# Routed layers of a four-layer early-fusion network: two-byte one-hot tables with eight slots innermost, and the owners of tiles computed behind the counts

**Profile.** The page is one execution under the profiler, slowest core; times in us unless marked ns, Lnnn a source line. Parts: engine busy times, 40 slices in busy tenths (PEclk is TensorE's granted clock), DMA queues, the critical chain, the costliest instruction groups (busy, mean ns, idle before and its releaser), DMA issues. The chain is left out here.

```text
span 1821.5 us, 35955 instructions
## 1 busy us (share of the span) xinstructions
PE 1619.2 (89%) x13405; PEld 1136.1 (62%) x13425; DVE 1020.2 (56%) x2819; ACT 749.2 (41%) x1439; POOL 557.3 (31%) x530
## 2 busy tenths in 40 slices
PE   7999689997996799979888877999999998889996
PEld 5677479976775699757645553222224775558886
DVE  2487722225888322258525665888886776942221
ACT  1266123323542111135524544899994553211111
POOL 1231022226001242265101112555553101325543
PEclk9999689997997899979889999999999998989998
DMA  6000445521004455212010114999992004026662
GB/s 227 1 2 2 159 159 182 183 88 44 1 0 163 158 182 182 91 29 76 35 46 1 42 51 138 385 395 370 360 327 103 2 2 151 4 72 187 187 186 35
DMA packets 97448, 228.04 MB, mean 125 GB/s; under 512 B 24298, under 2 KB 55754, under 8 KB 96394
## 3 DMA queue, kind: packets, MB, share of 16 engines
q1 hardware_dynamic: 77527, 206.13, 32.0%
q0 software_dynamic: 19552, 19.63, 4.4%
q10 hardware_dynamic: 210, 0.15, 0.0%
HBM read 198.91 MB, written 26.56 MB: 124 GB/s over the span
## 5 line engine op out<-in xcount | busy, mean ns | idle before, releaser
L2845 ACT ACTIVATE l2s_hidden<-ps,pack_l2f 128x816 f32<-128x816 f32 x256 | 226.8, 937 | 19.0 <-PE ps L2769 9.7
L2864 POOL TENSOR_TENSOR l2s_gated<-l2s_hidden,l2s_whole 128x408 f32<-128x408 f32 x128 | 136.7, 1068 | 104.0 <-PE ps L2777 104.0
L2887 DVE TENSOR_TENSOR l2s_gated<-l2s_hidden,l2s_whole 128x816 f32<-128x816 f32 x128 | 143.4, 1120 | 28.1 <-ACT l2s_hidden L2845 25.1
L2344 POOL DMA_INDIRECT l_xt<-rows_in,l_tokens x66 | 63.2, 957 | 250.8 <-PE ps L2357 193.6
L2385 PE MATMUL ps<-l_down,l_hidden 128*128 x792 | 139.8, 327 | 0.0
L2385 PEld LDWEIGHTS ps<-l_down,l_hidden 128*128 128x128 f32 x792 | 127.3, 190 | 0.4
L131 PE MATMUL ps<-pack_const 128*128 128x512 bf16 x366 | 98.2, 427 | 22.7 <-PEq L165 6.0
L2368 PE MATMUL ps<-l_xtT,l_up 128*128 128x128 f32 x792 | 101.2, 278 | 3.4 <-DVE l_xtT L2620 3.4
L2368 PEld LDWEIGHTS ps<-l_xtT,l_up 128*128 128x128 f32 x792 | 98.2, 194 | 4.5 <-DVE l_xtT L2620 4.5
L2464 ACT ACTIVATE l_hidden<-ps,l_down 128x128 f32<-128x128 f32 x198 | 54.6, 375 | 91.6 <-PE ps L2373 91.6
L3199 POOL DMA_INDIRECT out<-l3c_part,l3c_chosen_place x32 | 57.1, 1785 | 98.6 <-DVE l3c_part L3318 90.0
(11 more groups left out here) (514 smaller groups left out, 3664.0 us busy)
## 6 DMA issues: line engine op xcount, KB each, us to landing
l2s_whole<-g_whole SPq DMA_DIRECT2D x128, 612.0 KB, 7.1
l_up<-in_l_up SPq DMA_DIRECT2D x66, 576.0 KB, 3.8
l3c_wg<-in_l_gate SPq DMA_DIRECT2D x16, 576.0 KB, 4.9
l3c_wu<-in_l_up SPq DMA_DIRECT2D x16, 576.0 KB, 6.5
l3c_wd<-in_l_down SPq DMA_DIRECT2D x16, 576.0 KB, 3.9
slots_out<-l_y SPq DMA_DIRECT2D x66, 96.0 KB, 2.3
l_down<-in_l_down SPq DMA_DIRECT2D x8, 675.0 KB, 7.9
l_down<-in_l_down SPq DMA_DIRECT2D x8, 576.0 KB, 8.0
```

The source lines that it names most:

```text
L2344: pool.indirect_dma_start(xt[:, i % 3, :], None, xs, bass.IndirectOffsetOnAxis(ap=tokens[:, i:i + 1], axis=0))\
L2845: act.activation(hidden[:, p % kept, :, :], ps[:, 0, 2 * (p % 2):2 * (p % 2) + 2, 0:NG], ACT.Gelu_apprx_tanh, bias=w.at("b1")[:, s * MT + ...
L2864: pool.tensor_tensor(gated[:, (4 * n + 1) % ring, :], hidden[:, 2 * n % kept, 1, :], whole[:, n % ahead, 0, :], ALU.mult).then_inc(late_re ...
L2887: dve.tensor_tensor(gated[:, at:at + 2, :], hidden[:, (2 * n + 1) % kept, :, :], whole[:, n % ahead, 1:3, :], ALU.mult).then_inc(gated_rea ...
```

**Starting point.**

| what | value |
|---|---|
| median of 3 runs | 1826.01 us (1823.01 to 1833.23) |
| the profiled execution's own time | 1823.17 us |
| its span | 1821.5 us |
| mean granted clock of TensorE | 0.937 of full speed |
| busy: PE / PEld / DVE | 1619.2 / 1136.1 / 1020.2 us |
| busy: ACT / POOL | 749.2 / 557.3 us |

**Task.**

```python
T = xn.shape[0]                                   # 16 * 102 tokens
logits = xn @ gate_w                              # (T, 8)
top_logits, top_idx = jax.lax.top_k(logits, 2)
top_gates = jax.nn.softmax(top_logits, axis=-1)
gates = jnp.zeros((T, 8)).at[jnp.arange(T)[:, None], top_idx].set(top_gates)
h = gelu(jnp.einsum('td,edh->teh', xn, w1) + b1)  # 192 -> 768
y = jnp.einsum('teh,ehd->ted', h, w2) + b2        # 768 -> 192
return jnp.einsum('ted,te->td', y, gates)
```

**Patch.**

`splitf`, `named` and two new tables are two-byte (BF16). `rows_8` repeats every row number eight times and `sample_8` holds the samples' numbers; GpSimd writes both at the layer's start. The tables' axes are reordered from (column, row) to (block of eight columns, row, column in the block), so that eight columns are innermost; TensorE reads them with a stride of eight elements. The four steps that make `owner` move from behind the tables to right behind `tiles_of`. The filler becomes 10 products instead of 12 and moves ahead of the wait for `tokens_ready`.

```diff
@@ -2216,8 +2216,10 @@
         slotf = m.sb("slotf", [L, B, 2])
         slot = g["slot"]
         split = m.sb("split", [L, 2, B * 2], U32)
-        splitf = m.sb("splitf", [L, 2, B * 2])
-        named = m.sb("named", [L, B * 2, 2, TILES], BF16)
+        splitf = m.sb("splitf", [L, 2, 4, 8], BF16)
+        named = m.sb("named", [L, 2, 4, TILES, 8], BF16)
+        rows_8 = m.sb("rows_8", [L, 128, 8], BF16)
+        sample_8 = m.sb("sample_8", [L, 4, 8], BF16)
         token_sums = m.sb("token_sums", [128, 2 * TILES])
         tokens = m.sb("tokens", [128, TILES], U32)
         passed = m.sb("passed", [1, TILES, E01])
@@ -2230,9 +2232,9 @@
         hidden = m.sb("hidden", [128, 2, FM, 128])
         y = m.sb("y", [128, 2, D])
         at_row = x[:, 0:B, :].rearrange("p b d -> p (b d)")[:, 0:B * 128].bitcast(BF16)\
-                                   .rearrange("p (n r) -> p n r", n=2 * B)
+                                   .rearrange("p (c r n) -> p c r n", c=4, n=8)
         at_tile = x[:, 0:B, :].rearrange("p b d -> p (b d)")[:, B * 128:B * 128 + B * TILES].bitcast(BF16)\
-                                    .rearrange("p (n i) -> p n i", n=2 * B)
+                                    .rearrange("p (c i n) -> p c i n", c=4, n=8)
         dve_steps = m.sem("dve_steps")
         var_ready, rstd_ready = m.sem("var_ready"), m.sem("rstd_ready")
         z_ready, xT_ps, xT_ready = m.sem("z_ready"), m.sem("xT_ps"), m.sem("xT_ready")
@@ -2242,6 +2244,7 @@
         x_loaded, earlier = g["x_loaded"], g["earlier_moves"][phase]
         z_stored, at_row_ready, named_ready = m.sem("z_stored"), m.sem("at_row_ready"), m.sem("named_ready")
         tokens_ps, tokens_ready = m.sem("tokens_ps"), m.sem("tokens_ready")
+        counted = m.sem("counted")
         sums_kept = m.sem("sums_kept")
         x_before = 16 * (TILES // 3) * earlier
         up_loaded = [m.sem(f"up_loaded{j}") for j in range(3)]
@@ -2317,6 +2320,8 @@
 
         @block.gpsimd
         def _(pool):
+            pool.tensor_copy(rows_8[:, :, :], iota.unsqueeze(2).broadcast_to([L, 128, 8])).then_inc(counted, 1)
+            pool.tensor_copy(sample_8[:, :, :].rearrange("p c n -> p (c n)"), const.at("sample")).then_inc(counted, 1)
             for q in range(G):
                 pool.wait_ge(var_ready, q + 1)
                 pool.tensor_tensor(rstd[:, :, four(q)], shifted[:, :, four(q)],
@@ -2422,11 +2427,11 @@
             for n in range(2 * B):
                 if n % 8 == 0:
                     pe.wait_ge(at_row_ready, n // 8 + 1)
-                last = pe.matmul(ps[:, 1, 2, 0:2 * TILES], at_row[:, n, :],
-                                 named[:, n, :, :].rearrange("p a i -> p (a i)"), start=(n == 0), stop=(n == 2 * B - 1))
+                last = pe.matmul(ps[:, 1, 2, 0:2 * TILES].rearrange("p (a i) -> p a i", a=2), at_row[:, n // 8, :, n % 8],
+                                 named[:, :, n // 8, :, n % 8], start=(n == 0), stop=(n == 2 * B - 1))
             last.then_inc(tokens_ps, 1)
+            fill(pe, g, ps[:, 0, 0, :], 10)
             pe.wait_ge(tokens_ready, 1)
-            fill(pe, g, ps[:, 0, 0, :], 12)
             pe.wait_ge(owner_ready, 1)
             pe.wait_ge(down_loaded, 16 * E01)
             transposes(0)
@@ -2566,6 +2571,15 @@
                 steps.done(dve.tensor_tensor(tiles_of[(n + 1) % 2][:, 4:4 + E01], tiles_of[n % 2][:, 4:4 + E01],
                                              tiles_of[n % 2][:, 4 - far:4 + E01 - far], ALU.add))
             steps.wait()
+            steps.done(dve.tensor_tensor(passed[:, :, :], iota[0:1, 0:TILES].unsqueeze(2).broadcast_to([1, TILES, E01]),
+                                         tiles_of[1][0:1, 4:4 + E01].unsqueeze(1).broadcast_to([1, TILES, E01]),
+                                         ALU.is_ge))
+            steps.wait()
+            steps.done(dve.tensor_reduce(ownerf[:, :], passed[:, :, :], AX.X, ALU.add))
+            steps.wait()
+            steps.done(dve.tensor_scalar(ownerf[:, :], ownerf[:, :], float(E01 - 1), None, ALU.min))
+            steps.wait()
+            dve.tensor_copy(owner[:, :], ownerf[:, :]).then_inc(owner_ready, 1)
             steps.done(dve.scalar_tensor_tensor(rank[:, :, :],
                                                 tiles_of[1][:, 3:3 + E01].unsqueeze(1).broadcast_to([L, B, E01]), 128.0,
                                                 rank[:, :, :], ALU.mult, ALU.add))
@@ -2582,29 +2596,20 @@
             dve.tensor_scalar(split[:, 0, :], slot[:, :], 7, None, ALU.logical_shift_right)
             steps.done(dve.tensor_scalar(split[:, 1, :], slot[:, :], 127, None, ALU.bitwise_and))
             steps.wait()
-            steps.done(dve.tensor_copy(splitf[:, :, :], split[:, :, :]))
+            steps.done(dve.tensor_copy(splitf[:, :, :, :].rearrange("p a c n -> p a (c n)"), split[:, :, :]))
             steps.wait()
-            steps.done(dve.tensor_tensor(at_tile[:, :, :], iota[:, 0:TILES].unsqueeze(1).broadcast_to([L, 2 * B, TILES]),
-                                         splitf[:, 0, :].unsqueeze(2).broadcast_to([L, 2 * B, TILES]), ALU.is_equal))
+            dve.wait_ge(counted, 2)
+            steps.done(dve.tensor_tensor(at_tile[:, :, :, :], rows_8[:, 0:TILES, :].unsqueeze(1).broadcast_to([L, 4, TILES, 8]),
+                                         splitf[:, 0, :, :].unsqueeze(2).broadcast_to([L, 4, TILES, 8]), ALU.is_equal))
             steps.wait()
-            dve.tensor_tensor(named[:, :, 0, :], at_tile[:, :, :],
-                              const.at("sample").unsqueeze(2).broadcast_to([L, 2 * B, TILES]), ALU.mult)
-            dve.tensor_scalar(named[:, :, 1, :], at_tile[:, :, :], const.at("token"), None, ALU.mult)\
+            dve.tensor_tensor(named[:, 0, :, :, :], at_tile[:, :, :, :],
+                              sample_8[:, :, :].unsqueeze(2).broadcast_to([L, 4, TILES, 8]), ALU.mult)
+            dve.tensor_scalar(named[:, 1, :, :, :], at_tile[:, :, :, :], const.at("token"), None, ALU.mult)\
                .then_inc(named_ready, 1)
-            for n in range(0, 2 * B, 8):
-                dve.tensor_tensor(at_row[:, n:n + 8, :], iota.unsqueeze(1).broadcast_to([L, 8, 128]),
-                                  splitf[:, 1, n:n + 8].unsqueeze(2).broadcast_to([L, 8, 128]), ALU.is_equal)\
+            for n in range(4):
+                dve.tensor_tensor(at_row[:, n, :, :], rows_8[:, :, :],
+                                  splitf[:, 1, n, :].unsqueeze(1).broadcast_to([L, 128, 8]), ALU.is_equal)\
                    .then_inc(at_row_ready, 1)
-
-            steps.done(dve.tensor_tensor(passed[:, :, :], iota[0:1, 0:TILES].unsqueeze(2).broadcast_to([1, TILES, E01]),
-                                         tiles_of[1][0:1, 4:4 + E01].unsqueeze(1).broadcast_to([1, TILES, E01]),
-                                         ALU.is_ge))
-            steps.wait()
-            steps.done(dve.tensor_reduce(ownerf[:, :], passed[:, :, :], AX.X, ALU.add))
-            steps.wait()
-            steps.done(dve.tensor_scalar(ownerf[:, :], ownerf[:, :], float(E01 - 1), None, ALU.min))
-            steps.wait()
-            dve.tensor_copy(owner[:, :], ownerf[:, :]).then_inc(owner_ready, 1)
 
             dve.wait_ge(tokens_ps, 1)
             dve.tensor_copy(token_sums[:, :], ps[:, 1, 2, 0:2 * TILES]).then_inc(sums_kept, 1)
```

**Effect.** About level: a run takes 0.45% less time than it did.

The changed kernel takes 1818.9 us (median of 15 runs, 1806.08 to 1826.25), the kernel before 1827.19 us (15 runs, 1818.14 to 1833.23 but for one). The ratio is 0.9955, 95% interval 0.9933 to 0.9977: faster by 8.2 us, between 4.2 and 12.2 us. The one other run before took 5250.01 us, for a reason that is not known; without it the median is 1826.60 us and the gain 7.7 us. The profiled execution after took 1813.21 us, its span 1811.5 us, its mean granted clock 0.939.

The account below looks back on a forecast made before the run. The prediction took VectorE to bound the routed layers' stretch: 3.5 - 0.9 - 0.5 = 2.1 us per layer, 4.2 us for two, plus half of 1.21 us for the landing, about 5 us of 1826: 1821 us, 1815 to 1827 (8 in 10).

Parts of the forecast that it names:

- The halved tables: VectorE's table building in both routed layers: three two-operand kinds, now wholly two-byte, run at half their durations, saving 3.5 us per layer.
- The owner steps on the path: VectorE's owner steps, 1.28 us, now ahead of the tables; 0.4 us was exposed before, so 0.9 us net cost.
- TensorE's strided reads: TensorE's products of both tables, read with a stride of eight elements and fitting less inside shorter writes: 0.5 us allowed.
- VectorE bounds the stretch: Both routed layers' serial chain from tables to turned rows: VectorE sets its length, so time cut from it reaches the end.
- The gather's earlier landing: Layer 0: expert weights, no longer beside the gathers, let the gather land sooner, saving half of TensorE's 1.21 us idle.
- The clock: Start of layer 1: the filler ends before the gather lands, so it may begin slow like layer 0, losing 2 to 3 us.
- the tables' side: Both layers' table stretch: 3.5 us from shorter writes less 0.9 and 0.5 us, 2.1 us per layer, 4.2 us for two.

**Why the prediction was right in its time and wrong in its sum.**

The change took the kernel from 1827.19 to 1818.9 us. The main cause of the 8.2 us is that the owners of the tiles are known early. SyncE can then load the first three tiles' weights (1.7 MB) while VectorE still builds tables, and the first gather no longer shares the DMA engines with them: while it was under way in layer 0 the DMA engines moved 268 GB/s before and 42 GB/s after. With the weights' loads alone held back until the tokens were known, the kernel took 1829.94 us, ratio 1.0018 (0.9988 to 1.0048), and the stretch from the counts to the first down product, both layers added, went from 50.67 back to 57.30 us; it was 58.03 us before the change. (What is said below to hold by the stages is read from this stretch in the profiles.) With the owner steps put back behind the tables it took 1829.81 us, ratio 1.002 (1.0004 to 1.0036).

Everything hangs on the early owners, but they are not everything. Moved alone in the kernel before, the owner steps brought 3.04 us by the stages (1823.69 us, ratio 0.9983, 0.9959 to 1.0006). With the filler of 10 ahead of the wait as well it was 4.35 us (1825.27 us, ratio 0.999, 0.9966 to 1.0014), and with the two-byte tables on top 7.36 us. The last step is worth as much as the first; without the first, the other two together brought nothing.

The prediction was 1821 us, 1815 to 1827; 1818.9 us lies inside. It got there by terms that were off both ways; that their sum came near is in part luck.

**The halved tables** (3.5 us per layer forecast): right. The all-two-byte operations took 0.71, 0.71 and 2.49 us instead of 1.26, 1.26 and 4.62 us, 3.2 us per layer. The Trainium skill, "VectorE: DVE Perf Modes", in its table of perf-mode tiers, puts a two-operand operation at twice the speed on two-byte data and a one-operand one at four times. The trace agrees in kind: 1056 elements took 1.26 us mixed, 0.71 us all two-byte, and 0.49 us with one tensor operand, before and after.

**The owner steps on the path** (0.9 us net per layer for computing them ahead of the tables): right. With them moved alone, the token sums came 0.79 us later after the counts.

**TensorE's strided reads** (0.5 us per layer allowed): this is the step of the sum that failed, and with it the premise that VectorE bounds the stretch and all time cut from it reaches the end. The 32 products took 4.14 us instead of 2.47 us (129 ns each against 77 ns), so they, not the tables, now end last, and VectorE waits 2.52 us for them. Of 3.2 - 0.8 = 2.4 us only 0.64 us per layer reached the token sums; the stride cost 1.8 us. With the moved operand (the one that passes through the array) laid out plainly again and the weights still read with a stride of eight, the products took 2.42 us: the moved operand's stride is the cause. The Trainium skill, "SBUF — State Buffer", in its note on 16-byte cachelines (section "Door 1"), says that accesses that each cross into a new line pay a penalty, and sets the free stride at eight two-byte elements. Here the measurement decides: at a stride of just eight (16 bytes) this kernel's moved operand paid 52 ns on 66 columns, and its weight loads did not slow the products. That the lines are the reason is not shown.

**The gather's earlier landing** (half of the 1.21 us that TensorE idled for it, in layer 0 only): right in mechanism and far too small. From issue to the first turn of rows, layer 0 went from 5.66 to 3.15 us and layer 1 from 4.10 to 3.00 us, 3.6 us in all. The prediction looked only at the idle time behind the filler, though the filler itself moved ahead: with the filler of 12 kept behind the wait for the tokens, the turn came 4.3 us (layer 0) and 4.2 us (layer 1) after the gather's issue, when the filler ended, and the kernel took 1823.54 us. The Trainium skill, "DMA: Bandwidth & Descriptors", section "Queues, rings and completion order", says that each engine takes turns between its queues packet by packet. The traces fit this: in layer 0 the gather needed 3.15 us with the weights issued 9 us ahead, 4.5 us with them issued 0.2 us behind it, 5.7 us with them 0.2 us ahead, and 6.8 us with them 1.6 us ahead. In layer 1 it needed at most 4.1 us with them 0.2 us ahead; why less than in layer 0 is open.

**The clock** (layer 1 might start slow and lose 2 to 3 us; held out of the sum): wrong in sign. Before, TensorE idled 1.21 us ahead of layer 0's first turn and the clock fell to 0.50 inside the first tile; after, it idled 0.79 us and the clock stayed at 1.00, worth 10.33 - 7.68 = 2.65 us. Layer 1 kept its clock, at 7.71 against 7.58 us. The sixteen first tiles of the eight profiled kernels part the same way: where TensorE had idled up to 0.79 us ahead of the first turn (ten tiles) the tile took 7.54 to 7.93 us, and where it had idled 1.10 to 4.63 us (six tiles) 9.09 to 10.33 us. The Trainium skill, "TensorE: Matmul & The Clock Gate", section "HAM oscillation", tells of a kernel whose wait for a transfer after each burst of products drops the clock, so that the next burst starts slow. The waits there are of 3 to 5 us; here 1.10 us was followed by the low clock.

So the forecast of 4.2 us from the tables' side (both layers) and 0.6 us from the landing stands against 1.3 us from the tables' side, 3.6 us from the landing and 2.5 us from the clock (2.65 us less 0.13 us), 7.4 us in all. The change that gives its name to the kernel, the two-byte tables, is worth 3.0 us by the stages, though the ratio of the kernel with the old tables back, 0.999 (0.9966 to 1.0014), leaves room on both sides. Whether the remaining 0.8 us between the stages and the times lies elsewhere or is the spread of the runs stays open. The spread is wide enough for it: the kernel before alone had medians of 1827.19, 1824.83 and 1825.65 us in three sets of runs, and the kernel after was timed in the first alone.

**What to carry to other kernels.**

Look at what a value releases, not only at who waits longest for it: computed early, the owners cost 0.8 us on the path of each layer, and let large loads run under other work instead of beside the one small gather that TensorE waits for. When a layout is turned for one engine, cost its readers too, in their own durations: here VectorE's 3.2 us per layer were paid back by 1.8 us of strided products. And where TensorE waits at the head of a long loop, count the wait once as time and once more as a clock that may fall: here the first tile took 2.65 us less behind 0.8 us of idle time than behind 1.2 us.

**What the runs showed of the hardware that was not expected.**

- VectorE's strided two-byte writes: the product into `named` with its innermost step at 66 elements (132 bytes) took 4.85 us for 1056 elements, 4.6 ns each, where a packed write took 0.71 us. The one with a number per partition took 2.73 us against 0.49 us.
- Weight loads with a stride of eight two-byte elements did not slow the products (32 in 2.42 us, against 2.47 us with both operands plain), although a load's own record grew from 133 to 168 ns (medians); with the moved operand at the same stride too, they took 4.14 us.
- Executions of one kernel spread over 20 us (1806.08 to 1826.25 us after the change) and follow the mean granted clock: 0.943 at 1806.08 us, 0.930 at 1826.25 us, correlation -0.96 over 15 runs. The kernel with the early owners alone stayed within 1821.48 to 1825.18 us over 12 runs, at 0.933 to 0.935; why is open. The spread lies behind the routed layers: from layer 1's first down product to the end the profiled executions took 1197.5 to 1217.8 us.
